# Graph attention and neighbour maxima on 4,096 nodes: GpSimd pauses inside stage one's gathers, and stage two goes in groups of four blocks

## The diff under test

In stage one GpSimd waits within a batch k: ahead of its 8th gather for `rowe_done` of batch k-1 (from k = 1), and ahead of its 13th, where a batch has so many, for `mback_done` of batch k-1. Each is what VectorE's next step of the batch before waits for. All other engines' programs of stage one stay as they are.

Stage two goes in groups of up to four blocks: 35 groups of four, two of two and two of one, 39 in all. The ring holds six groups, again 24 blocks, and GpSimd waits for room once per group. TensorE does four transposes and signals once, four transposes back and signals once; its products signal only where a group or a unit ends (68 places). One scan of up to 128x512 and one copy of up to 128x512 take the place of four of 128x128; the scan always goes on from the last column before it, since its flags start it anew where a row begins. OL is still built by four instructions a group. TensorE's order in a step is: transposes of group g, back of g-1, products of g-2. The semaphores' counts follow.

The diff (the body of `row_maxima` is that of before, now a function, with the wait shown):

```diff
@@ -708,6 +708,12 @@
                         pool.wait_ge(agg_done, plan.tiles(plan.free_after[k])[-1] + 1)
                     for b in range(plan.size[k]):
                         n = plan.block0[k] + b
+                        if b == 7 and k:
+
+                            pool.wait_ge(rowe_done, k)
+                        if b == 12 and plan.whole(k - 1):
+
+                            pool.wait_ge(mback_done, k - 1)
                         pool.indirect_dma_start(G[:, plan.at[k] + b, :], None, wh_table,
                                                 bass.IndirectOffsetOnAxis(ap=idx[:, n:n + 1], axis=0)
                                                 ).then_inc(gathered[k % 2], 16)
@@ -1454,14 +1460,20 @@
 
         def sem(name):
             return ctx.enter_context(nc.semaphore(name))
-        NG = 24
+        Q = 4
+        NG = 6
         BACK = (3, 4, 7)
+        SIZES = [Q] * ((NB - 6) // Q) + [Q // 2] * ((NB - 2 - (NB - 6) // Q * Q) // 2)
+        SIZES += [1] * (NB - sum(SIZES))
+        GROUPS = [(sum(SIZES[:g]), w) for g, w in enumerate(SIZES)]
+        assert sum(SIZES) == NB and max(SIZES) == Q
+        GROUP_OF = [g for g, w in enumerate(SIZES) for _ in range(w)]
         rows_out = sbl("rows_out", [P, T, D])
-        G1 = sbl("G1", [P, NG, P])
+        G1 = sbl("G1", [P, NG, Q, P])
         onesf = sbl("onesf", [P, P])
-        S = sbl("S", [P, 5, P])
-        Sb = sbl("Sb", [P, 4, P])
-        OL = sbl("OL", [P, 6, P])
+        S = sbl("S", [P, 3, Q * P])
+        Sb = sbl("Sb", [P, 3, Q * P])
+        OL = sbl("OL", [P, 3, Q, P])
         pl = sbl("pl", [P, 1, P])
         found = [sem(f"g1_in{b}") for b in range(NG)]
         ones_ready, tr_done = sem("ones_ready"), sem("tr_done")
@@ -1471,56 +1483,66 @@
         block = ctx.enter_context(nc.Block("edges1"))
         LASTB = {plan.unit_block0[i] + plan.units[i][5] - 1: i for i in range(NV)}
         FIRSTB = {plan.unit_block0[i]: i for i in range(NV)}
+        ENDS = sorted(set(LASTB) | {n0 + w - 1 for n0, w in GROUPS})
+        ends_to = lambda m: ENDS.index(m) + 1
+        UNIT_OF = [max(v for v in range(NV) if plan.unit_block0[v] <= m) for m in range(NB)]
 
         @block.gpsimd
         def _(pool):
-            for n in range(NB):
-                if n >= NG:
-
-                    pool.wait_ge(tr_done, n - NG + 1)
-                pool.indirect_dma_start(G1[:, n % NG, :], None, h1_table,
-                                        bass.IndirectOffsetOnAxis(ap=idx[:, n:n + 1], axis=0)).then_inc(found[n % NG], 16)
+            for g, (n0, w) in enumerate(GROUPS):
+                if g >= NG:
+
+                    pool.wait_ge(tr_done, g - NG + 1)
+                for q in range(w):
+                    pool.indirect_dma_start(G1[:, g % NG, q, :], None, h1_table,
+                                            bass.IndirectOffsetOnAxis(ap=idx[:, n0 + q:n0 + q + 1], axis=0)).then_inc(found[g % NG], 16)
 
         @block.scalar
         def _(act):
-            for n in range(NB + 4):
-                if 0 <= n - 4 < NB:
-                    m = n - 4
-
-                    act.wait_ge(back_done, m + 1)
-                    if m >= 4:
-                        act.wait_ge(pool_done, m - 3)
-                    nc.scalar.copy(Sb[:, m % 4, :], ps[:, BACK[m % 3], 0:P]).then_inc(sb_ready, 1)
+            for g, (n0, w) in enumerate(GROUPS):
+
+                act.wait_ge(back_done, g + 1)
+                if g >= 3:
+                    act.wait_ge(pool_done, ends_to(sum(GROUPS[g - 3]) - 1))
+                nc.scalar.copy(Sb[:, g % 3, 0:w * P], ps[:, BACK[g % 3], 0:w * P]).then_inc(sb_ready, 1)
 
         @block.tensor
         def _(pe):
             pe.wait_ge(ones_ready, 1)
 
             nc.tensor.matmul(ps[:, 6, 0:3], onesf[:, :], missed[:, 0:3], start=True, stop=True).then_inc(miss_done, 1)
-            for n in range(NB + 5):
-                if 0 <= n - 1 < NB:
-                    m = n - 1
-
-                    pe.wait_ge(found[m % NG], 16 * (m // NG + 1))
-                    if m >= 3:
-                        pe.wait_ge(scan_done, m - 2)
-                    nc.tensor.transpose(ps[:, m % 3, 0:P], G1[:, m % NG, :], ident[:, :]).then_inc(tr_done, 1)
-                if 0 <= n - 3 < NB:
-                    m = n - 3
-                    pe.wait_ge(scan_done, m + 1)
-                    if m >= 3:
-                        pe.wait_ge(sb_ready, m - 2)
-                    nc.tensor.transpose(ps[:, BACK[m % 3], 0:P], S[:, m % 5, :], ident[:, :]).then_inc(back_done, 1)
-                if 0 <= n - 5 < NB:
-                    m = n - 5
-                    i = max(v for v in range(NV) if plan.unit_block0[v] <= m)
-                    pe.wait_ge(sb_ready, m + 1)
-                    pe.wait_ge(ol_ready, m + 1)
-
-                    if m in FIRSTB and i >= 2:
-                        pe.wait_ge(pool_used, i - 1)
-                    nc.tensor.matmul(ps[:, 5 + i % 2, 0:P], OL[:, m % 6, :], Sb[:, m % 4, :],
-                                     start=(m in FIRSTB), stop=(m in LASTB)).then_inc(pool_done, 1)
+            for step in range(len(GROUPS) + 2):
+                if step < len(GROUPS):
+                    g, (n0, w) = step, GROUPS[step]
+
+                    pe.wait_ge(found[g % NG], 16 * sum(SIZES[g % NG:g + 1:NG]))
+                    if g >= 3:
+                        pe.wait_ge(scan_done, g - 2)
+                    for q in range(w):
+                        last = nc.tensor.transpose(ps[:, g % 3, q * P:(q + 1) * P], G1[:, g % NG, q, :], ident[:, :])
+                    last.then_inc(tr_done, 1)
+                if 0 <= step - 1 < len(GROUPS):
+                    g, (n0, w) = step - 1, GROUPS[step - 1]
+                    pe.wait_ge(scan_done, g + 1)
+                    if g >= 3:
+                        pe.wait_ge(sb_ready, g - 2)
+                    for q in range(w):
+                        last = nc.tensor.transpose(ps[:, BACK[g % 3], q * P:(q + 1) * P], S[:, g % 3, q * P:(q + 1) * P], ident[:, :])
+                    last.then_inc(back_done, 1)
+                if 0 <= step - 2 < len(GROUPS):
+                    g, (n0, w) = step - 2, GROUPS[step - 2]
+                    pe.wait_ge(sb_ready, g + 1)
+                    pe.wait_ge(ol_ready, g + 1)
+                    for q in range(w):
+                        m = n0 + q
+                        i = UNIT_OF[m]
+
+                        if m in FIRSTB and i >= 2:
+                            pe.wait_ge(pool_used, i - 1)
+                        last = nc.tensor.matmul(ps[:, 5 + i % 2, 0:P], OL[:, g % 3, q, :], Sb[:, g % 3, q * P:(q + 1) * P],
+                                                start=(m in FIRSTB), stop=(m in LASTB))
+                        if m in ENDS:
+                            last.then_inc(pool_done, 1)
 
         @block.vector
         def _(dve):
@@ -1533,43 +1555,53 @@
             ch.step(V.scalar_tensor_tensor(out=missed[:, 2:3], in0=missed[:, 0:1], scalar=2.0 ** 24, in1=missed[:, 2:3], op0=ALU.is_ge, op1=ALU.add))
             ch.step(V.tensor_tensor(missed[:, 2:3], missed[:, 1:2], missed[:, 2:3], ALU.add))
             ch.step(V.tensor_copy(missed[:, 3:4].bitcast(I32), missed[:, 2:3]))
-            for n in range(NB + 7):
-                if n < NB:
-
-                    dve.wait_ge(tr_done, n + 1)
-                    if n >= 5:
-
-                        dve.wait_ge(back_done, n - 4)
-                    if n:
-                        dve.wait_ge(scan_done, n)
-                    start = 0.0 if n in FIRSTB else S[:, (n - 1) % 5, P - 1:P]
-                    V.tensor_tensor_scan(S[:, n % 5, :], flags[:, n * P:(n + 1) * P], ps[:, n % 3, 0:P], start, ALU.mult, ALU.max
+
+            def row_maxima(m):
+                i = LASTB[m]
...
+                dve.wait_ge(pool_done, ends_to(m))
...
+            for step in range(len(GROUPS) + 2):
+                if step < len(GROUPS):
+                    g, (n0, w) = step, GROUPS[step]
+
+                    dve.wait_ge(tr_done, g + 1)
+                    if g >= 3:
+
+                        dve.wait_ge(back_done, g - 2)
+                    if g:
+                        dve.wait_ge(scan_done, g)
+                    start = S[:, (g - 1) % 3, SIZES[g - 1] * P - 1:SIZES[g - 1] * P] if g else 0.0
+                    V.tensor_tensor_scan(S[:, g % 3, 0:w * P], flags[:, n0 * P:(n0 + w) * P], ps[:, g % 3, 0:w * P], start, ALU.mult, ALU.max
                                          ).then_inc(scan_done, 1)
 
-                    if n >= 6:
-                        dve.wait_ge(pool_done, n - 5)
-                    V.tensor_scalar(OL[:, n % 6, :], iota[:, 0:P], meta[:, n, 2:3], last_q[:, n:n + 1], ALU.is_equal, ALU.mult
-                                    ).then_inc(ol_ready, 1)
-                m = n - 6
...
+                    if g >= 3:
+                        dve.wait_ge(pool_done, ends_to(sum(GROUPS[g - 3]) - 1))
+                    for q in range(w):
```

(26 more changed lines are left out.)

18 lines of the change are left out of this document (removed).

## The program it belongs to

```python
def _L0_gnn_ref(h, adj, W, a):               # graph attention, 4 heads of 32
    Wh = (h @ W).reshape(N, H, D)
    e = s_src[:, None, :] + s_dst[None, :, :]        # scores of Wh with both halves of a
    e = jnp.where(e >= 0, e, ALPHA * e)
    e = jnp.where(adj[:, :, None] > 0, e, NEG_INF)
    attention = jax.nn.softmax(e, axis=1)
    h_prime = jnp.einsum('ijh,jhd->ihd', attention, Wh)
    return jax.nn.elu(h_prime.reshape(N, H * D))

def _L1_gnn_ref(x, adj):                     # maximum over the neighbours, 0 where there are none
    ...
h = jnp.maximum(_layernorm(x), 0.0)
x = x + _L0_gnn_ref(h, adj, L0_gnn_W, L0_gnn_a)
h = jnp.maximum(_layernorm(x), 0.0)
x = x + _L1_gnn_ref(h, adj)
```

## Where the time went without the edit

| | us |
|---|---|
| timed runs | 634.14, 618.42, 625.61 |
| their median | 625.61 |
| profiled execution | 619.35 |
| its span, first to last instruction | 617.6 |
| stage one's batches 3 to 8 in it | 127.8 to 335.7 |
| stage two in it, from the first gather | 382.4 to 611.0 |

### One profiled run, no edit

How to read it: one execution, slowest core, us unless ns; L and a number is a source line. 1 busy time by engine, 2 the same in 40 slices (tenths; PEclk the granted TensorE clock), 3 DMA queues, 4 the chain that set the end, 5 groups by cost and what they waited for, 6 DMA issues and landing times. The chain is left out here.

```text
span 617.6 us, 8203 instructions
## 1 busy us (share of the span) xinstructions
PE 348.8 (56%) x2410; PEld 258.7 (42%) x2410; DVE 350.5 (57%) x1375; ACT 154.7 (25%) x429; POOL 332.1 (54%) x360
## 2 busy tenths in 40 slices
PE   1847667592939385461707371511755666566764
PEld 1732334361617153251707370301643554455553
DVE  7976767772928284572818656311644554454575
ACT  1731312321314142432413242100111111121122
POOL 7927075254555637274563703774665666666620
PEclk9958588697878879595856696555677667666578
DMA  8938999994979869127120401121121122222211
GB/s 294 418 127 314 399 357 402 364 377 145 369 237 382 296 247 339 50 57 287 41 55 10 136 26 51 52 55 34 47 53 47 48 59 57 55 57 64 61 39 33
DMA packets 28740, 100.97 MB, mean 163 GB/s; under 512 B 6869, under 2 KB 13397, under 8 KB 20501
## 3 DMA queue, kind: packets, MB, share of 16 engines
q1 hardware_dynamic: 16245, 76.33, 31.8%
q0 software_dynamic: 9344, 19.75, 13.1%
q10 hardware_dynamic: 3104, 4.33, 1.9%
HBM read 93.92 MB, written 6.46 MB: 163 GB/s over the span
## 5 line engine op out<-in xcount | busy, mean ns | idle before, releaser
L711 POOL DMA_INDIRECT G<-wh_table,idx x146 | 149.3, 1022 | 112.2 <-DVE idx L1266 70.8
L1481 POOL DMA_INDIRECT G<-h_table,idx x146 | 137.8, 944 | 75.9 <-issue 35.5
L1546 DVE TENSOR_TENSOR_SCAN S<-adjf,S,psf 128x128 f32<-128x128 bf16 x107 | 51.0, 477 | 83.8 <-remote 38.7
L1513 PE MATMUL psf<-identf,S 128*128 128x128 f32 x146 | 58.1, 398 | 71.5 <-issue 53.7
L1522 PE MATMUL psf<-Sb,OL 128*128 128x128 f32 x292 | 85.2, 389 | 19.3 <-issue 12.2
L1493 ACT COPY Sb<-psf 128x128 f32<-128x128 f32 x146 | 37.4, 266 | 194.3 <-PE psf L1513 86.7
L883 PE MATMUL psf<-adjf,packw 128*128 128x512 f16 x256 | 75.1, 437 | 16.2 <-DMA adjf<-in_adj_dram 13.7
L1522 PEld LDWEIGHTS psf<-Sb,OL 128*128 128x128 f32 x292 | 67.3, 285 | 28.7 <-issue 19.8
L1513 PEld LDWEIGHTS psf<-identf,S 128*128 128x128 f32 x146 | 28.4, 195 | 86.5 <-issue 63.5
L1507 PE MATMUL psf<-identf,G 128*128 128x128 f32 x146 | 54.8, 375 | 6.6 <-DMA G<-h_table,idx 5.2
L961 PE MATMUL psf<-Xb,Rm 128*128 128x24 bf16 (+3 forms) x292 | 14.1, 185 | 71.8 <-DVE Rm L1216 71.8
(11 more groups left out here) (165 smaller groups left out, 564.9 us busy)
## 6 DMA issues: line engine op xcount, KB each, us to landing
adjf<-in_adj_dram SPq DMA_DIRECT2D x64, 1024.0 KB
adjf<-keep_table SPq DMA_DIRECT2D x4, 960.0 KB
G<-wh_table,idx POOLq DMA_INDIRECT x146
G<-h_table,idx POOLq DMA_INDIRECT x146
out_dram<-rows_out SPq DMA_DIRECT2D x32, 64.0 KB
wh_table<-OQ ACTq DMA_DIRECT2D x7, 272.0 KB, 8.5
h_table<-h1b ACTq DMA_DIRECT2D x3, 384.0 KB
xsf<-in_x_dram SPq DMA_DIRECT2D x2, 512.0 KB, 9.7
```

Of the source, the lines that this page charges most:

```text
L711: pool.indirect_dma_start(G[:, plan.at[k] + b, :], None, wh_table, bass.IndirectOffsetOnAxis(ap=idx[:, n:n + 1], axis=0)).then_inc(gathere ...
L1481: pool.indirect_dma_start(G1[:, n % NG, :], None, h1_table, bass.IndirectOffsetOnAxis(ap=idx[:, n:n + 1], axis=0)).then_inc(found[n % NG], 16)
L1513: nc.tensor.transpose(ps[:, BACK[m % 3], 0:P], S[:, m % 5, :], ident[:, :]).then_inc(back_done, 1)
L1546: V.tensor_tensor_scan(S[:, n % 5, :], flags[:, n * P:(n + 1) * P], ps[:, n % 3, 0:P], start, ALU.mult, ALU.max).then_inc(scan_done, 1)
```

## Measured

The edit saved 7.1% of the run time.

The changed kernel took 578.23 us (median of four runs, 576.18 to 579.2) beside 624.23 for the kernel before: a ratio of 0.929, 95% interval 0.921 to 0.936. The forecast was 573 us, range 536 to 616. The profiled execution took 576.18 us (span 574.5), 43.2 less than the 619.35 before.

A forecast was written before the change was run, and what follows sets the result against it. It took TensorE's late signals during GpSimd's back-to-back gathers as the bound. From the profiled 619.35 us it took 30 (stage one) and 22.3 (stage two), giving 567.0, or 573 us as a median; range 536 to 616.

The forecast's parts named there:

- What bounds the kernel: Both stages: time goes into waits; TensorE's completion signals come late while GpSimd gathers back to back, through some 2.6 us after.
- R2: Rival, both stages: signals late for a reason unrelated to GpSimd, so a pause frees nothing; 614 us, chance 0.12.
- Case B: Stage one: signals after the first pause held again until the batch's end; gains 6.1 us in batch 3, 4.1 in batch 7.
- the share of 38%: Stage one: part of two batches' 26.7 us idle time gained, applied to 77.7 us of waits in six batches: 30 us.
- R5: Rival, stage one: waits are met before GpSimd reaches them, so the order stays; 603 us, chance 0.06.
- I take 26.3 / 3 = 8.8, as the signals are a third: Stage two: GpSimd's waiting for room, 26.3 us before, falls to 8.8 us with 146 signals instead of 438.
- R3: Rival, stage two: lateness goes by gathers, not signals; GpSimd waits as before and the drain stays; 595 us, chance 0.16.
- the drain: Stage two: time from the last gather's end to VectorE's last result, 19.8 us before, forecast 15 (10 to 20).
- Everything else fits beside the gathers: Stage two: per group, TensorE 3.4 us, scan with OL 3.2, ScalarE at most 1.0, against four gathers' 5.0 us.
- one scan about every 5.0 to 5.5 us: Stage two: sign that the prediction is right, together with GpSimd's waits well under 35.5 us.
- R1: Rival, both stages: all signals prompt, with the best stage two; 528 us, chance 0.08.
- R4: Rival, stage two: a group's signals pass only when GpSimd stops, 33 stops of 2.6 us; slower, 655 us, chance 0.08.

## Review

### Why the prediction was right in its total and wrong in its split

**What bounds the kernel: right.** Late signals of TensorE while GpSimd gathers were the bound, and pauses of GpSimd let them through: in batch 7 the maxima start 0.11 us behind their scores in the pause, for 2.8 us before. The Trainium skill ("SBUF — State Buffer", section "Who interferes with whom") says of the ports of SBUF that TensorE waits on nobody. The prediction took that to speak against late signals; the section doesn't speak of signals, and for these, as waiters see them, the measurement decides. R2, which had another cause for the lateness, falls with the ratio of 0.936 for stage one's waits alone.

**Stage one: right, a little low.** Case B gave 6.1 us for batch 3 and 4.1 for batch 7; the traces have 8.1 and 4.3. From batch 3's first gather to batch 9's it took 207.9 us and now takes 297.52 - 124.81 = 172.7, 35.2 less, where the share of 38% had given 30. Two details differ. The pauses were 1.0 to 1.5 us in batches 3 to 6 and 3.0 and 3.7 in 7 and 8, where the scores by row themselves came later. And the signals after a pause were not held to the batch's end: dq in batch 7 came 2.9 us late, in the middle of the gathers. R5 (waits met before GpSimd reaches them) falls: from batch 2 on the first wait stopped GpSimd in every batch; the second was met in time only in batches 3, 7 and 8.

**Stage two: the step that failed is "I take 26.3 / 3 = 8.8, as the signals are a third".** GpSimd's waiting did not follow the number of signals: gathers plus waits took 209.4 us, so 209.4 - 182.5 = 26.9 us of waiting in place of 8.8, though the signals went from 438 to 146. R3 had the mechanism: lateness goes by gathers. It had the drain wrong, which fell to 12.2 us (the prediction took 15). So the term was 18 us too good, the drain 3 too bad, and stage one 5.7 too low: 22.3 became 7.0 and 30 became 35.7, which left the sum 9 us from the profiled time. That the median was only 5 away is owed to the step from the profiled time to the median, 6 us in the forecast and 2 in the runs. A forecast that is right by errors of opposite sign is in part luck, and half a forecast; the table of gathers and drains is what it lacked, and the trace of before had it: 1.43 us a gather over the whole of stage two.

**Everything else fits beside the gathers: right.** The scan of 128x512 took 1.28 us, and no group of TensorE needed 5 us by itself. But "one scan about every 5.0 to 5.5 us" was wrong: between two stops scans come in bursts, 2.4 us apart behind a stop (494.61 and 497.01), and then 5 to 15 us behind the end of their transposes.

**R1 and R4: fell.** R4's price of 2.6 us a stop was about right (30.9 / 13 = 2.4), but there were 13 stops for the 33 groups behind the first six, and not one in each.

### What to carry to other kernels

Where one engine issues many small transfers without a break, look at what the other engines' signals do meanwhile: a waiter that starts within a few microseconds of the last transfer, long after its producer went on, is the sign. Divide the stretch by the number of transfers; if that rate (1.43 us here) stays the same whatever you change around it, then spacing the transfers at this rate cost nothing here and served as well as stops placed by hand, and a shorter ring saved the drain. Fewer signals helped only where they shortened the drain.

### What the runs showed of the hardware

- Gathers by GpSimd of up to 128 rows can be issued every 1.25 us, but in stage two they took 1.43 to 1.45 us on the average in ten kernels, with 64 or 128 rows and 256 or 512 bytes each, in single blocks or groups, with rings of 8 to 24 blocks (in the kernel spaced at 1.44 us that is the spacing itself). At 1.36 us apart GpSimd still waited 9.9 us for room, at 1.44 not at all.
- While gathers run closer than that, and at 1.44 us apart still by 2.8 us in the median, it is TensorE's signals that are late, by far more than those of the other engines. In the changed kernel a scan of VectorE ends at 485.23 and TensorE starts on it at 485.29. TensorE's transposes back of the group before end at 479.62, and ScalarE, which copies them, starts at 488.17, 8.5 us later. ScalarE ends at 488.76 and TensorE starts at 488.81. The transposes back that start at 485.29 are copied only from 494.66 on, again 8 us behind their end:

```profile
479.02 0.60 PE L1530 MATMUL psf<-identf,S 128*128 128x128 f32 x4
...
483.95 1.28 DVE L1591 TENSOR_TENSOR_SCAN S<-adjf,S,psf 128x512 f32<-128x512 bf16 x1 [4.63 <-remote]
...
485.29 1.12 PE L1530 MATMUL psf<-identf,S 128*128 128x128 f32 x4 [4.34 <-DVE S L1591]
...
488.17 0.59 ACT L1507 COPY Sb<-psf 128x512 f32<-128x512 f32 x1 [9.90 <-issue]
...
488.81 0.58 PE L1542 MATMUL psf<-Sb,OL 128*128 128x128 f32 x1 [2.41 <-issue]
```

- Open: what of a gather is left behind, if not its transfer, and why it is TensorE's signals that are seen to wait for it. The trace doesn't tell a late signal from a late end, since the end of a matmul in it is modelled. Nor does a run tell a backlog from signals that pass only in the time between two gathers: that time comes to 1.43 - 0.94 = 0.49 us a gather in the changed kernel and to 1.43 - 0.90 = 0.53 with half the rows. A gather of more than 128 rows, which would show whether the cost falls with their number, wasn't tried, and neither was stage one paced together with the ring of two.
